# First attention: ten more units of lead for norms and projections, heads in another order, stores on ACT's queue

## The edit

- The norm of group g+1 and its projections are made ten units earlier (`LEAD = 10`), so those of group 1 come before the first unit; the loops of all engines start at unit -10.
- A block is now made of the heads j*4+quad instead of quad*4+j. The columns of the weights of k and q are put in that order on POOL (`by_head`). A scratch row then holds all four blocks side by side, and one set of transfers loads the turned operands of two blocks (`load_turned(pair)`, 5 transfers for 8 units instead of 10); the plain operands are still loaded by block.
- The stores to the scratch go from ACT's queue, the loads stay on SP's. The bias loads go on ACT's queue, in 8 pieces.
- At the start, only the first scratch is zeroed ahead of the first store, later inputs and the first weights of the experts come behind the first loads, and the two `apart_q` buffers are cleared on ACT instead of POOL. On POOL the other memsets come ahead of the first norm.
- The split of the context for the second attention moves from units 13, 28, 45 and 51 here to steps of the first expert stage.

```diff
--- before.py
+++ after.py
@@ -106,13 +106,16 @@
 
 
 
-NORMS = [(2 * l + p, g) for l in range(2)
-         for p, g in ((0, 0), (0, 1), (0, 2), (1, 0), (0, 3), (1, 1), (1, 2), (1, 3))]
+NORMS = [(p, g) for p in range(2) for g in range(NG)]
+NORMS += [(2 + p, g) for p, g in ((0, 0), (0, 1), (0, 2), (1, 0), (0, 3), (1, 1), (1, 2), (1, 3))]
 NORM_NO = {item: n for n, item in enumerate(NORMS)}
 
 SPLIT_NO = {item: n for n, item in enumerate(item for item in NORMS if item[0] in (1, 2))}
 
-CONTEXT_STEPS = [13, 28, 45, 51]
+CONTEXT_STEPS = [17, 21, 25, 29]
+
+
+LEAD = 10
 
 
 OWN_STEPS = [{"stats": 0, "power": 1, "scale": 2, "turn": 3, "copy": 4, "bias": 6},
@@ -126,8 +129,9 @@
 
     g, u = divmod(n, UNITS)
     at = []
-    if g < NG - 1 and OWN_STEPS[l].get(stage) == u:
-        at.append((2 * l, g + 1))
+    own, step = divmod(n + LEAD, UNITS) if l == 0 else (g, u)
+    if own < NG - 1 and OWN_STEPS[l].get(stage) == step:
+        at.append((2 * l, own + 1))
     if 0 < g < NG and NEXT_STEPS[l].get(stage) == u:
         at.append((2 * l + 1, g - 1))
     return at
@@ -191,7 +195,8 @@
     gate_rows = nc.dram_tensor("gate_rows", [E, TOK], F32, kind="Internal").ap()
     slots = nc.dram_tensor("slots", [BLOCKS + 128, RPP * ROW], F32, kind="Internal").ap()
     picked = nc.dram_tensor("picked", [2 * TOK, D], F32, kind="Internal").ap()
-    stack = [nc.dram_tensor(f"stack{i}", [QUADS * 128, 2 * GROUP], F32, kind="Internal").ap() for i in range(2)]
+    stack = [{w: nc.dram_tensor(f"stack_{w}{i}", [128, QUADS * GROUP], F32, kind="Internal").ap() for w in "kq"}
+             for i in range(2)]
     w_split = nc.dram_tensor("w_split", [E * 128, 2 * WCOLS1], F32, kind="Internal").ap()
 
     with ExitStack() as ctx:
@@ -930,8 +935,11 @@
                 self.low = [b_(f"{w}_lo", [128, GROUP], F32R) for w in "kq"]
 
 
-                self.dense = {w: [b_(f"dense_{w}{i}_", [128, GROUP], F32R) for i in range(2)] for w in "kq"}
-                self.apart = {"k": [wkq_hi, wkq_lo], "q": [b_(f"apart_q{i}_", [128, BPG * 512], F32R) for i in range(2)]}
+                self.by_head = {w: b_("by_head_" + w, [128, D]) for w in "kq"}
+                self.dense_q = [b_(f"dense_q{i}_", [128, GROUP], F32R) for i in range(2)]
+                self.dense_k = [b_(f"dense_k{i}_", [128, 2 * GROUP], F32R) for i in range(2)]
+                self.apart_k = [wkq_hi, wkq_lo]
+                self.apart_q = [halves[:, 2 * TOK:4 * TOK], b_("apart_q", [128, 2 * BPG * 512], F32R)]
                 self.negmax = b_("negmax_b", [128, 3 * 4 * BPG])
                 self.own_head, self.own_batch = b_("own_head", [16, 4]), b_("own_batch", [16, BPG])
                 self.pick = b_("pick", [128, BPG * S], F32R)
@@ -943,7 +951,7 @@
                 self.o = [b_(f"o{i}_", [128, GROUP]) for i in range(2)]
                 self.ot = b_("ot", [128, GROUP])
                 self.kq_loaded, self.w_loaded, self.cleared = s("kq_loaded"), s("w_loaded"), s("cleared")
-                self.scaled, self.chosen = s("scaled"), s("chosen")
+                self.scaled, self.chosen, self.zeroed = s("scaled"), s("chosen"), s("zeroed")
                 self.kq_high, self.zero_rows = s("kq_high"), s("zero_rows")
                 self.stored = [s("k_stored"), s("q_stored")]
                 self.plain_in, self.turned_in = [s("plain_a"), s("plain_b")], [s("turned_a"), s("turned_b")]
@@ -956,7 +964,7 @@
 
             def projections(self, n):
 
-                g, u = divmod(n, UNITS)
+                g, u = divmod(n + LEAD, UNITS)
                 return [(g + 1, job) for job, at in enumerate((3, 5)) if u == at and g < NG - 1]
 
             def values_at(self, n):
@@ -982,12 +990,12 @@
             def project(g, job):
 
                 until(pe, bank6.read, bank6.before(("qk", 0, g, job)))
+                pe.wait_ge(A.scaled, job + 1)
                 if job == 0:
                     pe.wait_ge(ct_in[g], 16)
                 else:
-                    pe.wait_ge(A.scaled, 1)
                     pe.wait_ge(bank6.read, bank6.done(("norm", 0, g)))
-                pe.matmul(bank[6][:, :], A.w["kq"[job]][:, :], (ct, xt)[job][:, group(g)],
+                pe.matmul(bank[6][:, :], A.by_head["kq"[job]][:, :], (ct, xt)[job][:, group(g)],
                           start=True, stop=True).then_inc(bank6.filled, 1)
 
             def values(g):
@@ -1002,8 +1010,8 @@
                 block, b = divmod(n, BPG)
                 pe.wait_ge(A.plain_in[block % 2], 80 * (block // 2 + 1))
                 until(pe, A.maxed, n - 1)
-                pe.matmul(bank[n % 2][:, :], A.dense["q"][block % 2][:, tile(b)],
-                          A.apart["k"][block % 2][:, b * 512:(b + 1) * 512], start=True, stop=True).then_inc(A.scored, 1)
+                pe.matmul(bank[n % 2][:, :], A.dense_q[block % 2][:, tile(b)],
+                          A.apart_k[block % 2][:, b * 512:(b + 1) * 512], start=True, stop=True).then_inc(A.scored, 1)
 
             def turn_max(block):
                 pe.wait_ge(A.maxed, 4 * (block + 1))
@@ -1016,11 +1024,12 @@
                 block, b = divmod(n, BPG)
                 ps = bank[2 + n % 2]
                 pe.wait_ge(bank6.read, bank6.done(("shift", block)))
-                pe.wait_ge(A.turned_in[block % 2], 80 * (block // 2 + 1))
+                pair, at = block // 2, block % 2 * BPG + b
+                pe.wait_ge(A.turned_in[pair % 2], 80 * (pair // 2 + 1))
                 until(pe, A.exped, n - 1)
                 pe.matmul(ps[:, :], A.pick[:, tile(b)], A.shift[block % 2][:, :], start=True, stop=False)
-                pe.matmul(ps[:, :], A.dense["k"][block % 2][:, tile(b)],
-                          A.apart["q"][block % 2][:, b * 512:(b + 1) * 512], start=False, stop=True).then_inc(A.turned, 1)
+                pe.matmul(ps[:, :], A.dense_k[pair % 2][:, tile(at)], A.apart_q[pair % 2][:, at * 512:(at + 1) * 512],
+                          start=False, stop=True).then_inc(A.turned, 1)
 
             def weigh(n):
                 block, b = divmod(n, BPG)
@@ -1030,7 +1039,7 @@
                     until(pe, A.divided, block - 1)
                     pe.wait_ge(bank7.read, bank7.done(("V", 0, g)))
                 for j in range(4):
-                    at = (b * H + 4 * quad + j) * VCOL
+                    at = (b * H + QUADS * j + quad) * VCOL
                     ins = pe.matmul(bank[4 + block % 2][32 * j:32 * j + 32, tile(b)], A.v[g % 2][:, at:at + 32],
                                     A.pt[n % 3][:, tile(j)], start=True, stop=True)
                 ins.then_inc(A.weighed, 1)
@@ -1056,22 +1065,18 @@
                     ins = pe.matmul(bank[7][:, tile(b)], A.ot[:, tile(b)], A.wo[:, :], start=True, stop=True)
                 ins.then_inc(bank7.filled, 1)
 
-            pe.wait_ge(A.kq_loaded, 64)
             project(0, 0)
             norm_turn(pe, 0, 0)
             project(0, 1)
-            pe.wait_ge(A.w_loaded, 16 * A.n_loads)
-            values(0)
-            pe.wait_ge(A.chosen, 1)
-            for n in range(A.ahead):
-                score(n)
-            turn_max(0)
-            for n in range(NU + 3):
-                if n + A.ahead < NU:
+            for n in range(-LEAD, NU + 3):
+                if n + LEAD == 5:
+                    pe.wait_ge(A.w_loaded, 16 * A.n_loads)
+                    pe.wait_ge(A.chosen, 1)
+                if 0 <= n + A.ahead < NU:
                     score(n + A.ahead)
-                if n < NU:
+                if 0 <= n < NU:
                     score_turned(n)
-                if n % BPG == 2 and n // BPG + 1 < NU // BPG:
+                if n % BPG == 2 and 0 <= n // BPG + 1 < NU // BPG:
                     turn_max(n // BPG + 1)
                 if 1 <= n <= NU:
                     weigh(n - 1)
@@ -1118,13 +1123,42 @@
                 until(act, A.upright, block - 1)
                 act.activation(A.raw[block % 2][:, :], bank[4 + block % 2][:, :], ACT.Copy).then_inc(A.copied, 1)
 
+            def store(g, job):
+
+                act.wait_ge(bank6.read, bank6.done(("qk", 0, g, job)))
+                if g >= 2:
+                    for buf in range(2):
+                        act.wait_ge(A.plain_in[buf], 80 * 2 * (g - 1))
+                        act.wait_ge(A.turned_in[buf], 80 * (g - 1))
+                if g < 2:
+                    act.wait_ge(A.zero_rows, 32 * (g + 1))
+                parts = (A.high[job], A.low[job], A.high[job]) if job == 0 else (A.high[job], A.high[job], A.low[job])
+                for i, part in enumerate(parts):
+                    act.dma_start(stacked(g, "kq"[job], i), part[:, :].bitcast(F32)).then_inc(A.stored[job], 16)
+
+            nothing = zeros[:, 0:512].rearrange("p (o c) -> p o c", o=1).to_broadcast([128, 8, 512])
+
+            def clear(buf):
+                act.activation(buf[:, :].rearrange("p (n c) -> p n c", c=512), nothing, ACT.Copy).then_inc(A.zeroed, 1)
+
+            for w in "kq":
+                for j in range(4):
```

(163 more changed lines are left out.)

## The program it belongs to

```python
def _L0_xattn_ref(q, k, v, Wq, bq, Wk, bk, Wv, bv, Wo, bo):   # H = 16 heads of HD = 8
    qh = _split_heads(q @ Wq.T + bq)
    kh = _split_heads(k @ Wk.T + bk)
    vh = _split_heads(v @ Wv.T + bv)
    scores = jnp.einsum('bhqd,bhkd->bhqk', qh, kh) * SCALE
    attn = jax.nn.softmax(scores, axis=-1)
    out = jnp.einsum('bhqk,bhkd->bhqd', attn, vh)
    return merge_heads(out) @ Wo.T + bo

x = x + _L0_xattn_ref(_layernorm(x), ctx_1024, ctx_1024, ...)
x = x + _L0_ffn_ref(_layernorm(x), ...)      # 8 experts, all computed, and a shared one
x = x + _L1_xattn_ref(_layernorm(x), ctx_1024, ...)
x = x + _L1_ffn_ref(_layernorm(x), ...)      # the 2 best of 8 experts
```

## Where the time went without the edit

| | us |
|---|---|
| median of 3 runs | 822.69 |
| lowest to highest | 821.05 to 823.22 |
| profiled execution | 819.73 |
| its span | 817.9 |

### Profiler output for the unedited kernel

One profiled execution on the slowest core, in us unless ns is written; L12 is line 12 of the kernel. 1 busy time (PEld: TensorE's weight loads), 2 busy tenths in 40 slices (PEclk: granted clock), 3 DMA queues, 4 the chain that ended last, 5 costly groups with the idle time before them and its releaser, 6 DMA issues.

```text
span 817.9 us, 14473 instructions
## 1 busy us (share of the span) xinstructions
PE 676.1 (83%) x4254; PEld 516.4 (63%) x4254; DVE 541.4 (66%) x1321; ACT 474.8 (58%) x1247; POOL 288.0 (35%) x271
## 2 busy tenths in 40 slices
PE   1387777797996999999998999989999976869980
PEld 0144444445764777777686777767777766869970
DVE  5264565574666888877888775686686663737754
ACT  1032333346673888898787776666586641547760
POOL 6020202100202333321401585587646342625551
PEclk9998988999997999999999999999999997979995
DMA  5655454535998122101200033133010016769934
GB/s 156 216 159 156 138 160 120 161 107 76 232 157 223 78 77 77 68 28 59 107 0 1 2 117 131 52 114 144 27 50 28 2 18 218 270 230 343 356 134 154
DMA packets 69332, 101.06 MB, mean 124 GB/s; under 512 B 8556, under 2 KB 51952, under 8 KB 64400
## 3 DMA queue, kind: packets, MB, share of 16 engines
q1 hardware_dynamic: 50112, 87.34, 32.4%
q10 hardware_dynamic: 16656, 8.65, 7.3%
q0 software_dynamic: 2496, 4.24, 1.5%
HBM read 69.95 MB, written 31.16 MB: 124 GB/s over the span
## 4 chain that ended last, share of the span: by engine, by line
PE 53%; DVE 18%; DMA 11%; issue 9%; SPq 4%; ACT 3%; POOL 1%; DVEq 0%; POOLq 0%; ACTq 0%
PE bank L637 8%; PE bank L639 7%; PE bank L638 7%; PE bank L687 4%; DMA y<-slots 3%; PE bank L728 3%; DVE hl__x L1547 3%; PE bank L1484 3%; PE bank L1485 2%; PE bank L1486 2%; PE bank L710 2%; DMA stack<-q_lo 2%; DVE xn L316 2%; DMA gate__x<-gate_rows 1%; PE bank L1005 1%
## 5 line engine op out<-in xcount | busy, mean ns | idle before, releaser
L1547 DVE TENSOR_TENSOR hl__x<-h__x,hh__x 128x512 fp32r<-128x512 f32 x144 | 116.1, 822 | 40.0 <-ACT hh__x L1536 38.2
L1534 ACT ACTIVATE h__x<-bank,b 128x512 f32<-128x512 f32 x144 | 99.2, 689 | 50.0 <-PE bank L639 30.1
L1108 ACT ACTIVATE pt<-bank 128x512 f32<-128x512 f32 x64 | 38.2, 598 | 103.2 <-PE bank L1022 103.2
L1536 ACT ACTIVATE hh__x<-bank,b 128x512 fp32r<-128x512 f32 x144 | 98.0, 681 | 0.0
L311 POOL TENSOR_TENSOR rstd<-veps,minus_half 128x4 f32<-128x4 f32 x16 | 17.2, 1074 | 220.9 <-DVE veps L305 220.9
L783 ACT ACTIVATE p<-bank,negmax 128x128 f32<-128x128 f32 x256 | 90.2, 373 | 5.7 <-DVE negmax L837 5.7
L814 POOL TENSOR_TENSOR p<-p,rtotal 128x512 f32<-128x512 f32 x64 | 66.4, 1043 | 63.8 <-DVE rtotal L844 63.7
L1170 DVE TENSOR_REDUCE negmax_b<-bank 128x4 f32<-128x512 f32 x64 | 43.4, 686 | 56.4 <-PE bank L1005 56.4
L659 ACT ACTIVATE k_hi<-bank 128x512 fp32r<-128x512 f32 x64 | 38.2, 599 | 65.6 <-PE bank L639 64.0
L837 DVE TENSOR_REDUCE negmax<-bank 128x4 f32<-128x512 f32 x64 | 44.0, 688 | 44.2 <-PE bank L639 43.6
L1409 POOL TENSOR_TENSOR w_both<-w_raw,zeros 128x512 fp32r<-128x512 f32 x18 | 26.1, 1449 | 126.3 <-PE bank L1486 93.2
(11 more groups left out here) (227 smaller groups left out, 1884.6 us busy)
## 6 DMA issues: line engine op xcount, KB each, us to landing
halves<-w_split SPq DMA_DIRECT2D x13, 1088.0 KB, 7.0
w_both<-w_split SPq DMA_DIRECT2D x10, 1088.0 KB, 7.8
w_split<-w_both SPq DMA_DIRECT2D x8, 1088.0 KB, 5.0
slots<-blank ACTq DMA_DIRECT2D x1, 8450.0 KB, 67.8
gate__x<-gate_rows SPq DMA_DIRECT2D x7, 1024.0 KB, 4.7
w_raw<-in_w SPq DMA_DIRECT2D x9, 512.0 KB, 4.1
dense_q<-stack SPq DMA_DIRECT2D x16, 256.0 KB, 2.8
dense_k<-stack SPq DMA_DIRECT2D x16, 256.0 KB, 2.8
```

The source lines that it names most:

```text
L1534: act.activation(X.h[r][:, :], bank[r][:, :], ACT.Gelu, bias=bias).then_inc(X.acted, 1)
L1536: act.activation(X.h_hi[r][:, :], bank[r][:, :], ACT.Gelu, bias=bias).then_inc(X.hi_done, 1)
L1547: v.tensor_tensor(X.h_lo[r][:, :], X.h[r][:, :], X.h_hi[r][:, :].bitcast(F32), ALU.subtract).then_inc(X.lo_done, 1)
```

## A guess before measuring

It took the tensor engine to bound the first attention's steady stretches, and the store-and-load chain its group changes. 822.7 - 14 - 4 - 2 + 2 = 804.7, rounded down to 804 us, 8 times in 10 between 794 and 814.

## Measured

Slower: a run takes 1.9% more time than it did.

| | before | after |
|---|---|---|
| median of 4 runs, us | 822.33 | 837.94 |
| lowest to highest | 821.05 to 823.22 | 836.25 to 839.72 |
| span of the profiled execution | 817.9 | 837.9 |

The ratio is 1.0188, 95% interval 1.0148 to 1.0229: slower by 1.9%, or 15.5 us. Every timed run of the kernel after is slower than every one of the kernel before.

What follows compares the result with a forecast made beforehand.

Steps and rivals of the forecast that it cites:

- the term of 4 us: At the start, fewer memsets beside the xn instructions and one scratch zeroed instead of two: turned scores begin 4 us earlier.
- the term of 14 us: First attention, three changes of group: the lead takes store and load off the path, stalls close, 14 us less.
- the 2 us charged: On ACT, six issues a group and waits for the low parts ahead of the next exponential: about 2 us lost.
- Two us for moving the norm and projections of the second group into the start: Norm and projection of group 1 fall into the idle start: about 2 us less.
- nothing for the context split: The context split moves into a stage with room on the vector engine: no change in time.
- The way to the other side that it named: Stores block ACT's exponentials; first expert stage pays for context split and later weight load: 826 us; slower given 0.06.

## Review

### Why the prediction was wrong

**Main cause of the measured outcome.** The new scratch layout turned every write to it from a shape with 16 rows outermost into one with 4 (a narrow write), and such a write gets the work of only about 4 of the 16 DMA engines: in 11 us with stores alone the DMA share was 0.26 at 102 GB/s, where it was 0.71 at 225 GB/s in the kernel before. With the writes alone made wide (32 rows outermost), and everything else of the change left in, the kernel took 801.99 us (ratio 0.9808, 0.9755 to 0.9861) instead of 837.94 (ratio 1.0188). That is 0.038 of the time before, or 31 us (26 to 37 by the two intervals), from the shape of the writes; the rest of the change gave 15.8 us back, and 15.5 us of loss are left. The kernel before, with only its writes walking 4 rows outermost, took 863.78 us, 41 us more than unchanged (ratio 1.0495).

**The step that failed: the cost of a store after the change.** The prediction put the first turned score 4 us earlier, and its sum has no term for what a store costs in the new layout; the only durations that it names are those of the kernel before, 4.75 us for a store and 3.39 us for a k load. It says nothing of the new shape of the store. The last store of q of the first group took 13.2 us, against 3.93 in the same place before, and the first exponential came 16.4 us later than before. With wide writes it came at 42.0 us instead of 44.2, 2.2 us earlier: the term of 4 us had the right sign and half its size. The first plain score came 7 us earlier there (28.9 against 35.9 us), but then the tensor engine waited 4.5 us for the k load of the second block, which stood behind the paired load of the turned operands.

**The lead: right as a mechanism, hidden in the outcome.** The prediction said that three stalls at the changes of group would close and give 14 us. The stalls for k did close: the waits of the tensor engine for k there, 5.1, 5.1 and 4.5 us, are gone. But three others opened in the middle of the groups, 5.1, 4.5 and 4.0 us, each for a k load issued just behind the narrow q stores of a later group. With wide writes the loads beside the stores landed within 4.3 us instead of 8.5, and of the three waits one of 2.7 us was left. The attention from first to last exponential took 142.3 us, against 144.9 before. With wide writes it took 128.3 us; with wide writes and no lead it took 143.4, and the kernel was 14 us slower (ratio 0.9979 against 0.9808). So the term of 14 us was sized right, for stores that are fast.

**ACT's queue.** The prediction charged 2 us for the issues and the waits for the low parts. What blocked ACT at the start of the changed kernel was the width too: the issue of the last store of q in the first group took 2.35 us on ACT's queue and 0.64 us with wide writes. In the attention the issues are short, but they stand in ACT's order. Timeline of the changed kernel, at the change from the first group to the second:

```profile
84.80 0.53 ACTq L1137 DMA_DIRECT2D stack_k<-k_hi  x1
...
86.67 0.60 ACT L340 ACTIVATE xt<-bank 128x512 f32<-128x512 f32 x1 [1.78 <-DMA halves<-stack_q]
87.41 0.37 PE L1020 MATMUL bank<-ident,negmax_b 128*16 128x128 f32 x1 [3.15 <-ACT xt L340]
```

The three k stores are issued from 84.80 to 86.62 us, the copy `xt` for the norm stands behind them, and the tensor engine waits for it. (The profile puts ACT's idle time down to a load; the issues fill it.) The same happens at the next change, where the tensor engine waits 2.6 us. With wide writes the two waits are 3.2 and 2.8 us, so they do not come from the width. They fit the 2 us charged; what the move to ACT's queue costs or wins in all was not measured apart from the rest.

**The other terms.** Two us for moving the norm and projections of the second group into the start, and nothing for the context split, were not tested one by one. All terms but the lead come to 4 us saved in the sum; with wide writes and no lead the kernel was 1.7 us faster than before, by the interval between 3.9 us faster and 0.4 us slower. With wide writes the whole change gave 15.8 us (0.0192 of 822.33) where the terms add up to 18.0.

**The way to the other side that it named** was ACT held up by stores and the first expert stage slowed by the context split, with 826 us. The expert stage was slowed by 1 us at most: from first to last step on the vector engine (the low part of the hidden values) it took 234.8 us before (197.7 to 432.5) and 235.8 us after (211.4 to 447.2). ACT was held up by its issues, 7.6 us at the start and the short waits above. So a loss was named as possible, but not what caused it, and 838 us lie outside the range of 794 to 814.

The Trainium skill, "DMA: Bandwidth & Descriptors", section "Why a DMA increments its semaphore by 16 and not by 1", says that on these queues the lowest-numbered engines carry a transfer that doesn't use all 16. If so, narrow writes from two queues meet on the same engines. The traces here do not number the engines, so this stays unshown; what they show fits it: with only the zeroing made wide, the bias transfers of the other queue let POOL start on the weights at 9.47 us instead of 13.99, and the kernel became 7 us faster (ratio 1.0099 against 1.0188).

What stays open: whether the remaining 2 us of the change (ratio 0.9979 with wide writes and no lead) are a gain at all, and how they split over the pairing of blocks, the new start and ACT's queue. The 5.6 us by which the last stage was longer in the profiled execution after are not explained either; they are not in the difference of the timed runs.

### What to carry to other kernels

When a layout changes, write down the shape of every transfer that touches it, on both sides, before counting bytes: here the last of six stores of 256 KB was out of the way 2.7 or 13.3 us after its issue, by whether 32 or 4 rows stood outermost. A DMA share that stays near a simple fraction (0.26) at low GB/s while transfers are waiting points to too few engines. And a transfer that was taken out of the chain still runs: if it is slow, it holds up the loads beside it, and the stall opens in another place.

### What the runs showed of the hardware

- Several narrow writes in a row also hold up the queue that issues them. The two stores of q_hi and the one of q_lo took 3.95 and 2.35 us to issue on ACT's queue, against 1.23 and 0.64 us with wide writes; on SP's queue, in the kernel before with narrow writes, 4.08 and 2.33 us. These are the last three of six stores; the three ahead of them took 0.56 to 0.59 us each on ACT's queue, and the narrow stores of the later groups, issued three at a time, 0.5 to 0.7 us.

Timeline of the changed kernel, then of the one with wide writes:

```profile
25.18 3.95 ACTq L1137 DMA_DIRECT2D stack_q<-q_hi  x2
...
29.16 2.35 ACTq L1137 DMA_DIRECT2D stack_q<-q_lo  x1
31.56 3.62 ACT L1142 ACTIVATE apart_q<-zeros 128x4096 fp32r<-128x4096 f32 x1 [7.62 <-issue]
```

```profile
20.22 1.23 ACTq L1137 DMA_DIRECT2D stack_q<-q_hi  x2
```

  ACT's own work behind them waited 7.6 us for nothing but its issues.
- In the kernel before the four xn instructions of the first norm, on the vector engine, took 9.92 us while POOL's memsets ran from 6.99 to 15.8 us; one instruction alone took 8.94 us. In the changed kernel the memsets were over at 6.8 us, and the same four took 1.31 us. No run changed only this order.
